# A memory block and a six-layer local-attention stack in one launch: the stage between them as one pipeline, and another order of TensorE's work in the layer loop

### What does this kernel compute?

```python
x = hidden
x = x + layernorm(memory(layernorm(x)))
x = x + layernorm(stack(layernorm(x)))

def memory(hidden, ...):            # 16 chunks of 64 tokens, one after the other
    ...                             # gates, causal convolutions, and a recurrence over the chunks
    out = retrieved @ Wo.T
    out = out * rsqrt(mean(out * out, -1) + 1e-6) * norm_g
    gate = hidden @ gW.T + gb
    return out * gate

def stack(x):                       # 6 layers, 16 heads of 64, windows of 32 tokens
    for i in range(6):
        x = attn_layer(shift_tokens(x), Wqkv[i], q_scale[i], k_scale[i], Wo[i]) + x
        x = ffn_layer(shift_tokens(x), ln_g[i], ln_b[i], W1[i], b1[i], W2[i], b2[i]) + x
    return x

def attn_layer(x, ...):
    q, k, v = split(x @ Wqkv)       # heads of 64
    q, k = l2norm(q) * qs, l2norm(k) * ksc
    q = q * cos * scale + rotate_half(q) * sin * scale
    k = k * cos / scale + rotate_half(k) * sin / scale
    p = softmax(masked(8 * q @ k.T))    # own window and the one before
    return (p @ v) @ Wo

def ffn_layer(x, ...):
    a, g = split((layernorm(x) * ln_g + ln_b) @ W1 + b1)
    return a * gelu(g) @ W2 + b2
```

### What was edited?

Four things change together.

1. `output` does the work of `output`, the two layer norms, the transposes and the folding of weights of `prep`, as one software pipeline over eight groups of four windows. The norm weight goes into the gate's weights, the gate's bias comes by a product with a matrix of ones, the root-mean-square norm and the layer norm that follows it share one factor, the variances come from ScalarE's accumulating squares, and GpSimd makes the two passes of scaling and residual and scales `W1`. `x_mid` is still written, and not read back here.
2. The weights are loaded by SyncE's queue while the recurrence runs (`load_weights`, called in `chunks`). The tiles of `transformer` are allocated before the memory block (`buffers`), and scratch of the memory block lies in them.
3. In `stream`, TensorE's order has two stretches on 64-row operands, one of them of two sets of transposes and one of transposes, attention, scores and transposes; some stages come one step later (the second feed-forward product is now that of tile n-6), and scores have the psum region R4, attention R0, the probabilities' transposes R2.
4. GpSimd's order in `stream` is rotated: the sine and cosine products of the queries are in the step of their own tile, and the scaled tables have two slots. VectorE's and ScalarE's orders follow.

TensorE's new order, cut to the stages and what each waits for:

```diff
             def body(n, par, l=None):
-                if here(n, l): ... project(n, par, 0, R4, "queries_made")
-                if here(n - 3, l): ... transposes(R2, attn_out, "attn_transposed")
-                if here(n - 5, l): ... # w2 x activated -> b7, "ffn_projected"
-                if here(n - 1, l): ... transposes(R0, rotated_q, "q_transposed")
-                if here(n, l): ... project(n, par, 1, R2, "keys_made")
-                if here(n - 3, l): ... # wo x attn_out_t -> b6, "attn_projected"
-                if here(n - 1, l): ... transposes(R0, rotated_k, "k_transposed")
-                if here(n - 4, l): ... # w1 (gate) -> b7, "gate_made"
-                if here(n - 2, l): ... transposes(R4, probs, "probs_transposed")
-                if here(n - 1, l): ... # mask and scores -> R0, "scores_made"
-                if here(n - 2, l): ... # attention -> R4, "attn_made"
-                if here(n - 3, l): ... # center x MS -> b6, "mid_centred"
-                if here(n, l): ... project(n, par, 2, R2, "values_made")
-                if here(n - 4, l): ... # w1 (hidden) -> b7, "hidden_made"
-                if here(n - 3, l): ... # ones x squares -> R0, "variance_made"
+                if here(n - 4, l): ... # wo x attn_out_t -> b6[:, 384:512], "attn_projected"
+                if here(n - 3, l):
+                    free(l, ("values_in_sbuf", n - 1), ("variance_logged", n - 5), ("attn_in_sbuf", n - 4))
+                    wait(pe, "exps_made", n - 3, l)
+                    transposes(R2, probs[:, :, :, :].rearrange("p c a k -> p (c a k)"), "probs_transposed")
+                if here(n - 2, l):
+                    free(l, ("q_normed", n - 1), ("attn_normed", n - 4))
+                    wait(pe, "q_rotated", n - 2, l)
+                    transposes(R0, rotated_q, "q_transposed")
+                if here(n - 6, l): ... # w2 x activated -> b7[:, 384:512], "ffn_projected"
+                if here(n - 5, l): ... # w1 (gate) -> b6[:, 0:384], "gate_made"
+                if here(n - 2, l):
+                    wait(pe, "k_rotated", n - 2, l)
+                    free(l, ("probs_in_sbuf", n - 3), ("values_in_sbuf", n - 1))
+                    transposes(R2, rotated_k, "k_transposed")
+                if here(n - 3, l): ... # attention -> R0, "attn_made"
+                if here(n - 2, l):
+                    free(l, ("k_normed", n - 1), ("maxima_subtracted", n - 3))
+                    wait(pe, "k_in_sbuf", n - 2, l)
+                    ... # mask and scores -> R4, "scores_made"
+                if here(n - 3, l):
+                    wait(pe, "attn_normed", n - 3, l)
+                    transposes(R2, attn_out, "attn_transposed")
+                if here(n - 4, l): ... # center x MS -> b7[:, 0:128], "mid_centred"
+                if here(n, l): ... project(n, par, 0, R0, "queries_made")
+                if here(n - 5, l): ... # w1 (hidden) -> b6[:, 0:384], "hidden_made"
+                if here(n - 4, l): ... # ones x squares -> R2, "variance_made"
+                if here(n, l):
+                    free(l, ("maxima_subtracted", n - 2), ("k_normed", n - 1))
+                    project(n, par, 1, R4, "keys_made")
+                    free(l, ("variance_logged", n - 4), ("attn_in_sbuf", n - 3), ("k_in_sbuf", n - 2), ("values_in_sbuf", n - 1))
+                    project(n, par, 2, R2, "values_made")
```

GpSimd's order of a step, and VectorE's and GpSimd's parts of the new `output`:

```diff
             def body(n, par, l=None):
-                # t = n - 1: tables(t), x_copied(n), q_sin(t), q_cos(t), k_sin(t), q_rotated(t), k_cos(t), k_rotated(t)
+                # t = n - 1: x_copied(n), k_sin(t), q_rotated(t), k_cos(t), tables(n), k_rotated(t), q_sin(n), q_cos(n)
```

```diff
 def output(nc, e):
         @block.gpsimd
+            for g in range(GROUPS):
+                pool.wait_ge(s["gated_rstd"], g + 1)
+                pool.tensor_tensor(w3(gated[g % 2]), w3(gated[g % 2]), bc(gated_scale, g), ALU.mult)
+                pool.tensor_tensor(xg(g), xg(g), gated[g % 2], ALU.subtract)       # the residual: x
+                if g == 0: ... # the signs of qks
+                if 2 <= g:
+                    l = g - 2
+                    pool.tensor_scalar(w1[:, l, :], w1[:, l, :], lng[:, l:l + 1], None, ALU.mult)
+            pool.tensor_copy(T["w1_now"][:, :], w1[:, 0, :])
         @block.vector
-            for g in range(GROUPS):             # mean square, + gb, * norm_g, * rstd, product into Y
-                dve.tensor_reduce(...); dve.tensor_tensor(...); dve.tensor_tensor(...); dve.tensor_tensor(...)
-                dve.tensor_tensor(Y[:, g * N:(g + 1) * N], ga[:, r, :], on[:, r, :], ALU.mult)
+            for i in range(GROUPS + 3):
+                g, r = i, i % 2
+                if g < GROUPS:
+                    dve.tensor_tensor(gated[r], OUT[r], gate[r], ALU.mult)
+                    dve.tensor_reduce(gated_sum[:, g, :], w3(gated[r]), AX.X, ALU.add)
+                    dve.scalar_tensor_tensor(out=w3(gated[r]), in0=bc(gated_sum, g), scalar=1.0 / DIM, in1=w3(gated[r]),
+                                             op0=ALU.mult, op1=ALU.subtract)
+                    dve.tensor_reduce(out_squares[:, g, :], w3(squares[r]), AX.X, ALU.add)
+                if g == 0: masks()
+                g = i - 1
+                if 0 <= g < GROUPS:
+                    dve.tensor_reduce(mid_sum[:, g, :], w3(xg(g)), AX.X, ALU.add)
+                    dve.scalar_tensor_tensor(out=w3(mid[g % 2]), in0=bc(mid_sum, g), scalar=1.0 / DIM, in1=w3(xg(g)),
+                                             op0=ALU.mult, op1=ALU.subtract)
+                g = i
+                if g < GROUPS: ... # gated_v, 4 elements a row
+                g = i - 1
+                if 0 <= g < GROUPS:
+                    dve.scalar_tensor_tensor(out=w3(mid_normed[g % 2]), in0=w3(mid[g % 2]), scalar=-1.0, in1=bc(mid_scale, g),
+                                             op0=ALU.mult, op1=ALU.mult)
+                g = i - 3
+                if 0 <= g < GROUPS:
+                    dve.tensor_copy(dst, spread(TURNED[g % 2], slice(0, 64)))      # lower half of XS
```

```diff
 def chunks(nc, ctx0, e):
+        @block.sync
+        def _(sp):
+            ... # WoT, gWT, norm_g, gb
+            sp.dma_start(e["Y"][:, :], e["hidden_in"]).then_inc(e["res_in"], 16)
+            load_weights(sp, e["T"])
+def load_weights(sp, e):
+    ... # masks, ln_g, ln_b, b1, b2, center; q_scale and k_scale, six broadcasts
+    sp.dma_start(w1[:, :, :], e["W1"]).then_inc(e["w1_all_in"], 16)
+    sp.dma_start(tab[:, :], e["rotary"]).then_inc(m_in, 16)
+    sp.dma_start(w2[:, :], e["W2"][:, 0, :]).then_inc(e["w2_in"], 16)
+    sp.dma_start(wqkv[:, 0, :], e["Wqkv"][0]).then_inc(e["wqkv_in"], 16)
+    sp.dma_start(wo[:, :].rearrange("p (c n) -> p c n", n=DIM), ...).then_inc(e["wo_in"], 16)
```

### Where does the old version spend its time?

One profiled execution on the slowest core, in us unless ns is written; L12 is line 12 of the kernel. 1 busy time (PEld: TensorE's weight loads), 2 busy tenths in 40 slices (PEclk: granted clock), 3 DMA queues, 4 the chain that ended last, 5 costly groups with the idle time before them and its releaser, 6 DMA issues. The chain is left out here.

```text
span 3497.0 us, 176070 instructions
## 1 busy us (share of the span) xinstructions
PE 3236.5 (93%) x74420; PEld 2378.0 (68%) x74420; DVE 2647.3 (76%) x4384; ACT 2637.5 (75%) x4213; POOL 2958.1 (85%) x1733
## 2 busy tenths in 40 slices
PE   4761799999999999999999999999999999999994
PEld 2541467777777777777777777777777777777773
DVE  6565577777777777777777777777777777777776
ACT  4542478888888888888888888888888888888873
POOL 1311789999999999999999999999999999999991
PEclk9565799999999999999999999999999999999996
DMA  0004111111211111211111211111211112111111
GB/s 27 2 10 155 39 32 35 31 36 30 76 30 36 32 34 41 65 36 30 36 30 44 63 35 32 34 34 47 61 30 36 30 36 53 35 33 33 35 32 55
DMA packets 97447, 139.95 MB, mean 40 GB/s; under 512 B 31984, under 2 KB 41584, under 8 KB 96112
## 3 DMA queue, kind: packets, MB, share of 16 engines
q1 hardware_dynamic: 91680, 133.70, 15.2%
q10 hardware_dynamic: 5712, 5.49, 0.5%
HBM read 30.82 MB, written 4.19 MB: 10 GB/s over the span
## 5 line engine op out<-in xcount | busy, mean ns | idle before, releaser
L498 PE MATMUL R<-wqkv,xt 128*128 (+1 forms) x2304 | 1113.0, 606 | 12.8 <-POOL xt L806 6.6
L498 PEld LDWEIGHTS R<-wqkv,xt 128*128 128x128 f32 x2304 | 394.8, 191 | 310.6 <-issue 283.8
L811 POOL TENSOR_TENSOR rotated_q<-normed_q,scaled_tables 128x1024 f32<-128x1024 f32 x192 | 454.1, 2365 | 142.5 <-issue 120.9
L813 POOL TENSOR_TENSOR normed_q<-normed_q,scaled_tables 128x1024 f32<-128x1024 f32 x192 | 455.1, 2370 | 15.1
L822 POOL TENSOR_TENSOR rotated_k<-rotated_k,normed_k 128x1024 f32<-128x1024 f32 x192 | 453.1, 2360 | 15.1
L818 POOL TENSOR_TENSOR rotated_q<-rotated_q,normed_q 128x1024 f32<-128x1024 f32 x192 | 454.6, 2368 | 0.0
L820 POOL TENSOR_TENSOR normed_k<-normed_k,scaled_tables 128x1024 f32<-128x1024 f32 x192 | 454.4, 2367 | 0.0
L816 POOL TENSOR_TENSOR rotated_k<-normed_k,scaled_tables 128x1024 f32<-128x1024 f32 x192 | 452.9, 2359 | 0.0
L551 PEld LDWEIGHTS b<-attn_out_t,wo 128*128 128x128 f32 x3072 | 374.2, 192 | 90.9 <-issue 90.9
L551 PE MATMUL b<-attn_out_t,wo 128*128 128x128 f32 x3072 | 375.2, 275 | 0.3 <-issue 0.3
L698 ACT ACTIVATE attn_out_t<-R 128x1024 f32<-128x1024 f32 x192 | 196.6, 1024 | 211.4 <-PE R L510 211.4
(11 more groups left out here) (278 smaller groups left out, 6872.6 us busy)
## 6 DMA issues: line engine op xcount, KB each, us to landing
values_ring<-values_raw SPq DMA_DIRECT2D x1536, 64.0 KB, 2.0
wqkv<-in_Wqkv SPq DMA_DIRECT2D x6, 1536.0 KB, 6.8
wo<-in_Wo SPq DMA_DIRECT2D x6, 512.0 KB, 4.0
keys_t<-in_zeros SPq DMA_DIRECT2D x5, 512.0 KB, 4.1
w<-in_W ACTq DMA_DIRECT2D x1, 2304.0 KB, 13.5
Y<-in_hidden SPq DMA_DIRECT2D x1, 2048.0 KB, 7.2
memory_res<-in_hidden SPq DMA_DIRECT2D x8, 256.0 KB, 2.9
x_mid<-Y SPq DMA_DIRECT2D x8, 256.0 KB, 2.0
```

The costliest lines, as they stand in the source:

```text
L498: mm = pe.matmul(region[:, 512 * h:512 * h + 512], x_tile[:, par, :], wf[:, bass.ds(o, 512)], start=True, stop=True)
L811: pool.tensor_tensor(Q4(rotated_q[:, :]), swapped(normed_q[:, :]), table(1), ALU.mult).then_inc(s["q_sin"], 1)
L813: pool.tensor_tensor(Q4(normed_q[:, :]), Q4(normed_q[:, :]), table(0), ALU.mult).then_inc(s["q_cos"], 1)
```

### How long did it take before?

| | |
|---|---|
| median of 3 runs | 3498.61 us (3497.6 to 3499.65) |
| profiled execution, its own time | 3498.83 us |
| its span | 3497.0 us |
| TensorE matmul busy | 3236.5 us (93%) |
| GpSimd busy | 2958.1 us (85%) |
| VectorE busy | 2647.3 us (76%) |
| ScalarE busy | 2637.5 us (75%) |
| mean granted TensorE clock | 0.948 |
| in 1000 to 2000 us: PE, POOL, DVE, ACT busy | 1000.0, 950.4, 786.2, 818.7 us; granted clock 1.00 |
| in 200 to 400 us: PE, POOL, DVE, ACT busy | 78.3, 52.3, 117.3, 61.6 us; granted clock 0.63 |

### Did it help?

The edit saved 1.6% of the run time.

The changed kernel takes 3441.17 us (median; 3440.58 to 3446.39), the kernel before 3498.11 us beside it (3496.46 to 3499.65): a ratio of 0.9837 [0.9823, 0.9852], or 57 us less. The forecast was 3351 us, 147 less.

The account below looks back on a forecast made before the run. It took the loop as limited by TensorE and GpSimd, with nothing overlapping before it. From 3498.6 us it took 75 ahead of the loop and 77 in it, added 5 for drain: about 3351 us, range 3300 to 3420.

Parts of the forecast that it names:

- the step that failed: In the layer loop, removing two of four 64-row stretches was to save 0.4 us a step, 192 times: 77 us less.
- price of the switches: In TensorE's loop order, entering a 64-row stretch costs about 0.2 us, leaving it half that; two stretches give 0.4 to 0.6.
- the pipeline's ends: At the layer loop's end, one more step of drain was to cost about 5 us.
- the mechanism: Ahead of the loop, the load wait goes and norms and transposes join the output pipeline: about 75 us less.
- the forecast's start: Ahead of the loop, about 44 us of VectorE passes, 12 of drain and 5 for loop start should end near 283 us.
- 12 of drain: Ahead of the loop, three groups of drain in the output pipeline were estimated at about 12 us.
- The strongest way to the other side: In the loop, scores, attention and transposes wait for other engines, adding 0.5 us a step: 96 us lost, 3520 us; slower 0.04.

### Why the forecast had the direction right and the size too large

**The main cause of what was measured.** The kernel became 57 us faster because the stage between the memory block and the layer loop became one pipeline without the wait for weights. With this part alone and the old loop it took 3452.69 us against 3495.73 us, 43 us less. The new loop order added only some 14 us (57 - 43; by the intervals of the two, between 4 and 26), because what it saved was mostly given back, in the steady steps and in the fill. In the steps the transfer of the values had come to go out just ahead of the scores. With that transfer made to wait for the scores, and nothing else altered, the kernel took 3396.75 us, about 44 less than the change as it was made.

**The loop: the step that failed.** The forecast took 0.4 us a step, 77 us in all, from two removed stretches on 64-row operands; the steady step became 0.15 us shorter, 26 us in all. As a price of the switches the 0.4 held: the second feed-forward product, the gate, the queries' transposes and the joined projections became 0.46 us a step shorter from start to start. The way to it was in part luck. The forecast read 0.2 us for entering a stretch, from a stage of 0.86 us beside one of 0.67, and added half of it for leaving. But that stage had a stretch on either side, so its 0.2 us held both; with a 64-row neighbour on one side only such a stage takes 0.76 to 0.78 us. The 0.4 came out as the lower end of the range, two stretches at 0.2.

The term failed because it was carried to the total as if every other stage kept its duration. The scores went from 1.39 to 1.68 us. Its cause is the place of a transfer. The values' transfer waits for the attention; the old order had the scores ahead of the attention, the new one behind it, so the transfer went out 0.16 us ahead of the scores. In the run in which the transfer waits for the scores, these take 1.41 us and the step 15.39 us, 0.37 less than before, or nearly what the forecast had. What runs ahead of the scores has some part in it: with 64 attention products of 128 columns in place of 128 of 64 the scores take 1.51 to 1.54 us with the transfer still ahead of them, by 0.31 us. That VectorE or the psum region by itself held the scores back is ruled out, since the run that brought 1.41 us altered neither the region nor VectorE's order.

Why a transfer slows TensorE's short products isn't shown. It isn't the packets alone: over the steps from 1000 to 3000 us the 73rd of the 128 products starts 0.81 us into the scores where it starts 0.73 us with the transfer moved, so 0.08 of the 0.27 us are lost before the first packet, at 1.0 us. That TensorE's supply of instructions suffers would fit both runs, but no run tested it, and the queues that carry instructions moved nothing here (no packet from 1400 to 2380 us). The Trainium skill, "SBUF — State Buffer", section "SBUF: two separate sides", says that a transfer isn't slowed by a compute operation nor the other way round; as far as it concerns engines reading data that may stand, and the projections of keys and values kept their 3.44 us with the transfer beside them, but the scores' time moved by 0.27 us a step (1.68 to 1.41) with the transfer's place alone, so this stage of short products is not free of it.

**The loop: a term that was missing.** The forecast gave the pipeline's ends 5 us, for one more step of drain. The drain cost nothing that can be seen (the time from the last x copy on is 1.2 us shorter), but the fill, the first steps of the pipeline, grew by 17.6 us (from 210.9 to 228.5 us between the x copies of tiles 0 and 13). In this code, which runs once, TensorE stops for 1.0 to 2.6 us with nothing to wait for: ten times, 17.6 us in all, where it did so seven times, 11.6 us in all, before. Attention and scores, whose products are short and many, follow each other directly in the new order; with half the attention products the stops came to 5.6 us and the fill to 203.6, with the old loop it was 211.4. With the stops TensorE's granted clock in the fill went from 0.91 to 0.88 of full speed. As an estimate from length times clock, the fill was 192 us of work at full speed before (210.9 x 0.91) and 201 after (228.5 x 0.88), so about half of the 17.6 us is the lower clock. With the steady steps' 26.3 us less, the loop's sum is 26.3 + 1.2 - 17.6, about 10 us, where 72 were forecast.

The Trainium skill, "Runtime: NRT & Kernel Launch", section "Instruction fetch mechanics", says that an engine's sequencer fetches its instructions by a transfer queue of its own while it executes, and that the cost is mostly hidden. The trace has such a queue, and each of the stops, before and after, ends 1.3 to 1.6 us behind a transfer of 16 KB on it; so here stops of up to 2.6 us are not hidden. That the transfers cause them is read from this coincidence, and no run altered it alone.

**Ahead of the loop: the mechanism held, the size did not.** The forecast let the loop begin at 283 us, 75 earlier; it began at 316.13, 42.5 earlier. The 33 us that are missing divide so: 8, 21 and 4. The recurrence ended 7.9 us later, as SyncE issued the weights while the recurrence's state was still being loaded: with the weights held until the state had come (and the biases' products spread), it ended at 221.34 in place of 227.03 us, which gives back 5.7. The seven distances of groups sum to 59.8 us where eight passes of 0.69 us a group make 38.6, so 21 us went there: VectorE was counted as if it ran alone, but it and ScalarE hand a group to and fro, with waits of 1.9 us on one side and 1.7 to 2.3 on the other in each, which makes 7.5 us (read from the trace; no run separated it); in the last three groups, where GpSimd begins to scale `W1` 0.1 us ahead of it, one pass takes 1.35 us for 0.69, which makes 8.3; and the 72 products for the biases, all in one turn of TensorE, held one group up for 5.5 us. Spreading them brought this group to 7.45 us, and with the later weights the kernel to 3423.27 us.

The last 4 us are the forecast's start. Its 44 us of passes, 12 of drain and 5 for the loop's start end at 283 when counted from 222, an instant that it doesn't name and that is 2.8 us behind the recurrence's end in the kernel before; VectorE's first pass came 6.8 us behind that end (233.80 against 227.03). The drain was estimated well: from the last group's first pass to the loop passed 22.6 us, where 5.5 + 12 + 5 = 22.5 were forecast.

**The strongest way to the other side** was that scores, attention and transposes each wait for another engine's pass and add 0.5 us a step. One of these stages did get longer, by 0.29 us, but with a transfer's place, not by another engine's pass.

**What stays open**: what in TensorE the transfer slows, and why the granted clock of the fill rose from 0.88 to 0.91 when only the stage ahead of it was eased. That clock is what shortened the fill by 7.5 us there, since length times clock stayed at 201 us. The transfer's new place and the eased front were not tried together.

### What carries over to other kernels?

When stages change places, follow every transfer that is tied to one of them by a semaphore: its issue moves with the stage, and what it then runs beside may lose what the reorder saves. In a pipeline of two engines that hand each group to and fro, a group costs the sum of both engines' passes along the chain, not the busy time of the fuller one. A price read between two rows can be right and the total wrong: list which stages have new neighbours, and price the code that runs once apart from the steady step, with the granted clock of its own stretch.

### What did the runs show of the hardware that was not expected?

- A transfer of eight pieces of 64 KB, its first issue 0.16 us ahead of a stage of 128 products of 64 columns, itself behind 128 such products, made that stage 1.68 us long; issued behind it, 1.41. Projections of keys and values kept their 3.44 us with the same transfer beside them.
- A stage of six products on 128 rows took 0.67 us between 128-row stages, 0.76 to 0.78 with a 64-row stage on one side and 0.87 with one on both, so each change of row count cost it about 0.1 us.
- In code that runs once, TensorE stopped for 1.0 to 2.6 us in the midst of such stages or just behind them, with idle time that no semaphore ended, and went on 1.3 to 1.6 us behind the end of a 16 KB transfer on an instruction queue; in the steady step shown there is no such stop.
- The same fill took 228.5 us at a mean granted clock of 0.88 and 221.0 us at 0.91: 201 us at full speed either way.
- A VectorE pass over 512 elements took 1.35 us instead of 0.69 when a GpSimd multiplication of 2.2 us had started 0.1 us ahead of it, and ended 0.8 us before that, so it wasn't held until the other was done. Started within 0.04 us of it, the pass kept its 0.69 us and the multiplication took 2.71.
